# Ranking the nodes by a histogram on TensorE in place of 49 counts on ScalarE

### What is the reference?

```python
# x: (6250, 128); src, dst: 206250 edges, dst sorted; edge_attr_64: (206250, 64)
def layer0(x):                                   # two rounds of graph convolution
    deg  = segment_sum(ones, dst, num_segments=6250)
    norm = rsqrt(max(deg, 1))[src] * rsqrt(max(deg, 1))[dst]
    h = relu(segment_sum((x @ W1)[src] * norm, dst) + b1)
    h = relu(segment_sum((h @ W2)[src] * norm, dst) + b2)
    return (x + h) * 0.5
def layer1(x):
    agg = segment_sum(edge_attr_64, dst)
    h = concatenate([x, agg, u[0] for every node])
    h = leaky_relu(h @ w1 + c1); h = leaky_relu(h @ w2 + c2)
    return h @ w3 + c3
x = x + layer0(relu(layernorm(x)))
x = x + layer1(relu(layernorm(x)))
```

### What was edited?

The heads are loaded as 55 x 25 in place of 1 x 1375. VectorE splits each head into its low seven bits and the rest and makes a one-hot matrix of each. TensorE multiplies the two in 25 accumulating matmuls, which gives the histogram of the heads over the nodes (128 x 49). VectorE makes a running sum over the 49 columns in six steps, and two f32 matmuls (a lower triangle, and all ones) give each node's rank among the heads. ScalarE writes all 49 columns of `row_i` and `cnt` at once, and the gathers wait for that once. Their buffer grows from 28 to 42 rows. The 49 activations of L627 go. The recounts stay. Four masks, one of them new, are now made after the one-hot matrices, and the histogram and the running sum stand in VectorE's queue ahead of `arel`, from which the first unit's one-hot matrix comes.

```diff
@@ -61,7 +61,7 @@
 AK = 512 // AH
 TURNS = AT // (AQ * AU)
 TA, TB_, TC_, TC = 2, 3, 7, 7
-RB = 4
+RB = 6
 CR = 3
 GB = 5
 SPLIT = [(k, min(GB, HI - k)) for k in range(0, HI, GB)]
@@ -76,6 +76,9 @@
 SB = 7
 SR = 150
 NSR = E // SR
+HP = 55
+HC = NSR // HP
+SCAN = 64
 FAR = 1e6
 CLIP = 1000
 SC1 = 4096.0
@@ -202,8 +205,6 @@
 
         with ExitStack() as pre:
             adst = sb("adst", [AH, 2, AE], I32, pre)
-            heads_i = sb("heads_i", [1, NSR], I32, pre)
-            heads = sb("heads", [1, NSR], F32, pre)
         with ExitStack() as pre:
             src_i = sb("src_i", [P, EC + 1], I32, pre)
             dst_i = sb("dst_i", [P, EC + 1], I32, pre)
@@ -219,16 +220,22 @@
 
         with ExitStack() as ph:
             rows = sb("rows", [P, RB * SB, SR], I32, ph)
-            cmp = sb("cmp", [P, CR, NSR], F16, ph)
             again = sb("again", [P, CR, SR], F16, ph)
-            heads_b = sb("heads_b", [P, NSR], I16, ph)
+            heads_i = sb("heads_i", [HP, HC], I32, ph)
+            split_i = sb("split_i", [HP, 2, HC], I32, ph)
+            split = sb("split", [HP, 2, HC], F16, ph)
+            head_lo = sb("head_lo", [HP, HC, P], F16, ph)
+            head_hi = sb("head_hi", [HP, HC, HI], F16, ph)
+            hist = sb("hist", [P, HI], F32, ph)
+            scan = sb("scan", [P, 2, SCAN + HI], F32, ph)
+            lower = sb("lower", [P, P], F32, ph)
+            square1 = sb("square1", [P, P], F32, ph)
             qlpad = sb("qlpad", [P, PADC * 2], F32, ph)
             rel = sb("rel", [P, P], F32, ph)
             below = sb("below", [P, P], F32, ph)
             corner = sb("corner", [P, P], F32, ph)
             tgt = sb("tgt", [P, HI], F32, ph)
             cnt = sb("cnt", [P, HI + 1], F32, ph)
-            sign = sb("sign", [P, HI], F32, ph)
             sign2 = sb("sign2", [P, HI], F32, ph)
             cnt2 = sb("cnt2", [P, HI], F32, ph)
             half = sb("half", [P, 1], F32, ph)
@@ -264,11 +271,11 @@
 
             tp = ps("tp1", [P, 2, 512], ph)
             agg_p = ps("agg_p", [P, AS, 512], ph)
-            heads_p = agg_p[:, :, :].rearrange("p b n -> p (b n)")
             small_p = ps("small_p", [P, 2, 512], ph)
             next_p = small_p[:, 0, 0:HI]
             mx_p = small_p[0:1, 0, 64:64 + HI]
-            norm_p = ps("norm_p", [P, 1], ph)
+            count_p = ps("count_p", [P, 512], ph)
+            hist_p, rank_p, norm_p = count_p[:, 0:HI], count_p[:, 64:64 + HI], count_p[:, 128:129]
             last_p = small_p[0:1, 0, 256:256 + AT]
             firstT_p, nextT_p, disT_p = (small_p[0:HI, 1, k * P:(k + 1) * P] for k in range(3))
             start_p = small_p[0:TP, 1, 3 * P:3 * P + FETCHES]
@@ -287,8 +294,8 @@
             s_heads = sem("s_heads", ph)
             s_heads_f = sem("s_heads_f", ph)
             s_heads_p = sem("s_heads_p", ph)
-            s_heads_b = sem("s_heads_b", ph)
-            s_counted = sem("s_counted", ph)
+            s_ranked = sem("s_ranked", ph)
+            s_scan = sem("s_scan", ph)
             s_row_f = sem("s_row_f", ph)
             s_rows_i = sem("s_rows_i", ph)
             s_rows = [sem(f"s_rows{b}", ph) for b in range(HI // SB)]
@@ -350,7 +357,7 @@
                                  ).then_inc(s_adst, 16)
                     sp.dma_start(adst[0:1, 0, :], dst[0:AE].rearrange("(q e) -> q e", q=1)).then_inc(s_adst, 16)
                     sp.dma_start(adst[AH - 1:AH, 1, :], dst[E - AE:E].rearrange("(q e) -> q e", q=1)).then_inc(s_adst, 16)
-                    sp.dma_start(heads_i[:, :], dst.rearrange("(a r c) -> a r c", a=1, c=SR)[:, :, 0]
+                    sp.dma_start(heads_i[:, :], dst.rearrange("(p r c) -> p r c", p=HP, c=SR)[:, :, 0]
                                  ).then_inc(s_heads, 16)
                     sp.dma_start(base_i[:, 1:AT], dst[AE - OVER:E].rearrange("(a t e) -> a t e", a=1, e=AE)[:, :, 0]
                                  ).then_inc(s_base, 16)
@@ -386,7 +393,11 @@
             def _(pool):
                 nc.gpsimd.iota(rel[:, :], [[1, P]], base=0, channel_multiplier=-1,
                                allow_small_or_imprecise_dtypes=True).then_inc(s_iota, 1)
-                nc.gpsimd.memset(ones[:, :], 1.0).then_inc(s_iota, 1)
+                nc.gpsimd.iota(iota_lo[:, :], [[1, P]], base=0, channel_multiplier=0,
+                               allow_small_or_imprecise_dtypes=True).then_inc(s_iota, 1)
+                nc.gpsimd.memset(scan[:, :, :], 0.0).then_inc(s_iota, 1)
+                nc.gpsimd.memset(square1[:, :], 1.0).then_inc(s_iota, 1)
+                nc.gpsimd.memset(ones[:, :], 1.0)
                 nc.gpsimd.iota(tgt[:, :], [[P, HI]], base=0, channel_multiplier=1,
                                allow_small_or_imprecise_dtypes=True).then_inc(s_targets, 1)
                 nc.gpsimd.memset(hot[:, :, :], 0.0).then_inc(s_const, 1)
@@ -402,21 +413,18 @@
                 nc.gpsimd.memset(from_i[:, 1:AROUNDS], 0).then_inc(s_const, 1)
                 nc.gpsimd.memset(from_i[:, 0:1], TURNS - 1).then_inc(s_const, 1)
                 nc.gpsimd.memset(cnt[:, HI:HI + 1], float(E)).then_inc(s_targets, 1)
-                nc.gpsimd.memset(half[:, :], NSR / 2.0 - 1.0).then_inc(s_targets, 1)
+                nc.gpsimd.memset(half[:, :], -1.0).then_inc(s_targets, 1)
                 nc.gpsimd.memset(qlpad[:, 0:PADC * 2:2], FAR).then_inc(s_pads, 1)
                 nc.gpsimd.memset(qlpad[:, 1:PADC * 2:2], 0.0).then_inc(s_pads, 1)
                 nc.gpsimd.iota(iota_mv[:, :], [[1, HI], [HI, PN]], base=0, channel_multiplier=0,
                                allow_small_or_imprecise_dtypes=True)
-                nc.gpsimd.iota(iota_lo[:, :], [[1, P]], base=0, channel_multiplier=0,
-                               allow_small_or_imprecise_dtypes=True)
                 nc.gpsimd.iota(pcode[:, :], [[MV * TP, FETCHES]], base=0, channel_multiplier=MV,
                                allow_small_or_imprecise_dtypes=True)
 
+                pool.wait_ge(s_rows_i, 1)
                 for k in range(HI):
-                    if k % SB == 0:
-                        pool.wait_ge(s_rows_i, k // SB + 1)
-                    if k % SB == 0 and k >= RB * SB:
-                        pool.wait_ge(s_recounted, k - (RB - 1) * SB)
+                    if k >= RB * SB:
+                        pool.wait_ge(s_recounted, k - RB * SB + 1)
                     nc.gpsimd.indirect_dma_start(
                         out=rows[:, k % (RB * SB), :], out_offset=None, in_=dst.rearrange("(r c) -> r c", c=SR),
                         in_offset=bass.IndirectOffsetOnAxis(ap=row_i[:, k:k + 1], axis=0)).then_inc(s_rows[k // SB], 16)
@@ -479,23 +487,36 @@
 
                 nc.vector.memset(h[:, HI - 1, :], 0.0).then_inc(s_pad, 1)
                 dve.sem_inc(s_moved, AS * AQ)
-                dve.wait_ge(s_iota, 1)
+                dve.wait_ge(s_heads, 16)
+                ch.step(nc.vector.tensor_scalar(split_i[:, 0, :], heads_i[:, :], P - 1, None, ALU.bitwise_and))
+                ch.link(nc.vector.tensor_scalar(split_i[:, 1, :], heads_i[:, :], 7, None, ALU.logical_shift_right))
+                ch.link(nc.vector.tensor_copy(split[:, :, :], split_i[:, :, :]))
+                dve.wait_ge(s_iota, 4)
+                for hot_h, t, width in ((head_lo, 0, P), (head_hi, 1, HI)):
+                    nc.vector.tensor_tensor(hot_h[:, :, :], iota_lo[0:HP, 0:width].unsqueeze(1).to_broadcast([HP, HC, width]),
+                                            split[:, t, :].unsqueeze(2).to_broadcast([HP, HC, width]), ALU.is_equal
+                                            ).then_inc(s_heads_f, 1)
+                nc.vector.tensor_scalar(lower[:, :], rel[:, :], 0.5, None, ALU.is_ge)
                 nc.vector.tensor_scalar(below[:, :], rel[:, :], -1.0, None, ALU.is_equal)
                 nc.vector.tensor_scalar(corner[:, :], rel[:, :], float(P - 1), None, ALU.is_equal)
                 nc.vector.tensor_scalar(ident[:, :], rel[:, :], 0.0, None, ALU.is_equal).then_inc(s_iota, 1)
                 ch.step(nc.vector.memset(inv[:, :], 1.0 / SC1))
-                dve.wait_ge(s_heads, 16)
-                nc.vector.tensor_copy(heads[:, :], heads_i[:, :]).then_inc(s_heads_f, 1)
+                ch_s = Chain(dve, s_scan)
+                dve.wait_ge(s_heads_p, 1)
+                ch_s.step(nc.vector.tensor_copy(hist[:, :], hist_p[:, :]))
+                ch_s.link(nc.vector.tensor_copy(scan[:, 0, SCAN:SCAN + HI], hist_p[:, :]))
+                for j in range(6):
+                    a, b, d = scan[:, j % 2, :], scan[:, (j + 1) % 2, :], 1 << j
+                    ch_s.link(nc.vector.tensor_tensor(b[:, SCAN:SCAN + HI], a[:, SCAN:SCAN + HI],
+                                                      a[:, SCAN - d:SCAN + HI - d], ALU.add))
                 dve.wait_ge(s_adst, 64)
                 dve.wait_ge(s_const, 8)
                 ch.link(nc.vector.tensor_copy(base_q[:, :], adst[:, :, 0]))
                 for t in range(2):
```

(44 more changed lines are left out.)

### Where does the old version spend its time?

The page is one execution under the profiler, slowest core; times in us unless marked ns, Lnnn a source line. Parts: engine busy times, 40 slices in busy tenths (PEclk is TensorE's granted clock), DMA queues, the critical chain, the costliest instruction groups (busy, mean ns, idle before and its releaser), DMA issues. The chain is left out here.

```text
span 1222.7 us, 29850 instructions
## 1 busy us (share of the span) xinstructions
PE 1083.6 (89%) x9678; PEld 703.1 (58%) x9679; DVE 716.5 (59%) x1164; ACT 600.6 (49%) x1353; POOL 283.1 (23%) x195
## 2 busy tenths in 40 slices
PE   4888999867999999999999966399999999999966
PEld 2778989866666666666666633354444444444421
DVE  4447775539999999999999719122222323323331
ACT  3989245507888888888888805012121121221221
POOL 3656101634961222222322014000000000000000
PEclk9988999985999999999999989699999999999986
DMA  6987899700565555555555599587788877777400
GB/s 220 309 290 260 298 301 307 239 17 16 185 200 191 191 191 191 191 191 191 191 191 191 187 283 369 179 243 225 251 246 253 253 240 226 234 227 227 154 9 9
DMA packets 227114, 255.86 MB, mean 209 GB/s; under 512 B 14106, under 2 KB 192399, under 8 KB 226920
## 3 DMA queue, kind: packets, MB, share of 16 engines
q1 hardware_dynamic: 112244, 147.77, 37.8%
q10 hardware_dynamic: 109828, 96.49, 24.5%
q0 software_dynamic: 4976, 10.71, 2.7%
HBM read 164.95 MB, written 90.00 MB: 209 GB/s over the span
## 5 line engine op out<-in xcount | busy, mean ns | idle before, releaser
L977 ACT CAST adj_all<-win_p 128x392 f32 x784 | 340.3, 499 | 55.1 <-issue 33.4
L1027 PEld LDWEIGHTS win_p<-adj_all,st 128*128 128x128 f16 x3136 | 215.1, 101 | 144.8 <-ACT adj_all L977 29.2
L1027 PE MATMUL win_p<-adj_all,st 128*128 128x98 f16 x3136 | 257.1, 213 | 22.7 <-ACT adj_all L977 17.1
L926 DVE TENSOR_TENSOR st<-iota_lo,code 128x2048 f16 x196 | 243.2, 1241 | 16.7 <-ACT code L966 9.0
L1586 PE MATMUL dense_p_b<-adj_all,g_hi 128*128 128x512 f16 (+1 forms) x637 | 231.6, 371 | 17.9 <-issue 17.5
L1042 PE MATMUL dense_p<-adj_all,g_hi 128*128 128x448 f16 x686 | 241.1, 352 | 1.3 <-DVE total L937 0.7
L1042 PE MATMUL dense_p<-adj_all,g_lo 128*128 128x448 f16 x686 | 241.7, 352 | 0.0
L1586 PE MATMUL dense_p_b<-adj_all,g_lo 128*128 128x512 f16 (+1 forms) x637 | 231.6, 371 | 0.0
L743 PE MATMUL agg_p<-ahot,arows 128*64 128x64 f32 x3240 | 204.9, 227 | 23.7 <-issue 15.6
L743 PEld LDWEIGHTS agg_p<-ahot,arows 128*64 128x64 f32 x3240 | 200.3, 142 | 28.6 <-issue 28.2
L926 DVE TENSOR_TENSOR adj_all<-iota_mv,code 128x1568 f16 x196 | 192.3, 981 | 0.0
(11 more groups left out here) (189 smaller groups left out, 902.0 us busy)
## 6 DMA issues: line engine op xcount, KB each, us to landing
adj_d<-adj_all ACTq DMA_DIRECT2D x14, 5488.0 KB, 19.5
adj_all<-adj_d SPq DMA_DIRECT2D x11, 6272.0 KB, 23.7
arows<-in_edge_attr_dram SPq DMA_DIRECT2D x45, 960.0 KB
adj_all<-adj_d ACTq DMA_DIRECT2D x1, 6272.0 KB, 35.7
disb<-dis_d SPq DMA_DIRECT2D x24, 256.0 KB, 5.4
arows<-in_edge_attr_dram SPq DMA_DIRECT2D x9, 640.0 KB
h<-in_x_dram ACTq DMA_DIRECT2D x4, 768.0 KB
hT_d<-hT ACTq DMA_DIRECT2D x12, 256.0 KB, 6.0
```

The source lines that it names most:

```text
L926: ins = nc.vector.tensor_tensor(hot[:, bass.ds((b * BG + j) % 2, 1), u, :, :] .rearrange("p a w (n t) -> p (a w) n t", t=2), iota[:, :].re ...
L977: nc.scalar.copy(adj[:, bass.ds(b % 2, 1), :, bass.ds(j * GN + k * WN, WN)] .rearrange("p b h d -> p (b h) d"), win_p[:, k % 4, 0:WP * MV] ...
L1027: ins = nc.tensor.matmul(win_p[:, k % 4, 0:WP * MV] .rearrange("p (h c t) -> p h c t", c=WP, t=PN)[:, :, c, :], st[:, odd, k // UW, pair, ...
```

### What were the times without the change?

| | before |
|---|---|
| median of 3 runs | 1233.54 us |
| the profiled execution's own time | 1224.38 us |
| its span | 1222.7 us |
| TensorE busy (matmul) | 1083.6 us, 89% |
| VectorE busy | 716.5 us, 59% |
| ScalarE busy | 600.6 us, 49% |
| GpSimd busy | 283.1 us, 23% |
| mean granted TensorE clock | 0.945 |
| last unit sum of the first stage ends | about 262 us |
| first adjacency block multiplied (L1027) | 275.75 us |

### What did the forecast say?

The prediction took the first stage's 54 units, a chain of TensorE, VectorE's one-hot matrices and loads, as the bound. 1233.5 + 2 for the start, 0 for the stalls, gave 1235 us, between 1222 and 1250.

### What happened to the run time?

Change in run time: +2.4%.

| | before | after |
|---|---|---|
| median (10 runs each) | 1235.88 us | 1262.37 us |
| lowest to highest | 1223.86 to 1248.83 | 1259.17 to 1266.89 |
| profiled execution's own time | 1224.38 us | 1262.38 us |
| its span | 1222.7 us | 1260.7 us |
| ScalarE busy | 600.6 us | 531.0 us |

The ratio is 1.0243, with a 95% interval of 1.0206 to 1.0280: the kernel became slower by 2.4%. (The two medians alone are 26.5 us, or 2.1%, apart; the two profiled runs are 38.0 us apart, because the profiled run of before is one of its quickest.) ScalarE did lose its 69.6 us of work.

A forecast was written before the change was run, and what follows sets the result against it.

The forecast's parts named there:

- ScalarE's counts were not on the path: ScalarE's 49 counts of 1.43 us, 69.8 us busy, lie outside the first-stage chain; removing them gains nothing on the path.
- The first unit starts 1 to 3 us later: Start of TensorE's first-stage units: added VectorE work less the removed f32 passes over the heads; 2 us in the sum.
- VectorE's work on the heads: Ahead of `arel`: split, one-hot matrices, masks, histogram and small steps add 6 to 7 us; TensorE's 4.92 us of passes go.
- The two stalls of before: TensorE's trickles at about 53 and 91 us, 23.2 us together, probably stay, each changing by a few microseconds; counted as 0.
- The other side: Strongest opposite outcome: the second stall falls behind the last gather and vanishes, taking about 8.5 us off, giving 1227 us.
- The loads of `x` and of the edges: These loads come about 10 us earlier, which changes no total.

### Why was the prediction wrong?

The forecast was 1235 us, no change to speak of, between 1222 and 1250 us; the kernel came out at 1262.37 us, 2.4% slower. The main cause: with the search done at once, nothing paces GpSimd's 49 indirect gathers any more. They follow each other from 26.7 to 89.9 us, mostly one in 1.25 us, and from 37 to 96 us TensorE issues one or a few matmuls in 0.7 to 2.8 us in place of one in 0.06 us. VectorE's instructions are held with TensorE's: it sits idle for 53.8 us ahead of adding the second unit, although that unit's 60 matmuls were issued by 60 us. With the same gathers spread over the units, two to each, and nothing else edited, the stall went and the kernel took 1221.49 us.

- **ScalarE's counts were not on the path: right.** 69.6 us of ScalarE's work went and nothing came of it. GpSimd's wait for the degrees after the last gather only grew, from 51.7 to 126.1 us.
- **The first unit starts 1 to 3 us later: right, but by luck, as two errors cancelled.** It starts 2.70 us later (29.06 against 26.36 us), behind VectorE's work on the heads, which was put at 6 to 7 us and took 12.7 us (7.30 to 20.04 us). Its two one-hot matrices were put at 1.9 and 0.8 us from another f16 comparison (1.24 us for 128 x 2048) and took 3.48 and 1.42 us, and the split took 4.14 us, beside GpSimd's fill of `agg`. Against that stood what the sum had left out: the heads, now on 55 partitions in place of one, landed at 7.30 us and not at 13.03 us. The running sum of six steps took 1.44 us, close to the 0.25 us each that was forecast.
- **The two stalls of before stay and may change by a few microseconds, so 0 in the sum: this is the step that failed.** VectorE's idle time ahead of stalled units went from 23.2 to 62.2 us. I had seen that TensorE trickled while gathers ran and that the gathers would now run without a pause, and still took both stalls over at about their old length. The length is given by how long the gathers run without a pause. Before, the counts on ScalarE released seven gathers at a time and so cut the run in pieces: with pauses of 4.12, 6.97 and 4.64 us between the batches, and GpSimd slowed to one gather in about 1.7 us where VectorE was at work. The change took the pauses away.
- **The other side was seen as faster only** (the second stall vanishing, 1227 us). The side on which the run of gathers grows into one stall of its own length was not priced. It could have been: the first trickle of before begins at 53.24 us and ends at 67.54 us, 2.2 us after the end of a batch (65.35 us), and the second ends 1.3 us after the end of another (96.76 us). An end that twice falls on the end of the gathers, for 49 gathers of 1.25 us on end, gives up to 61 us.
- **The stalls of before are the same thing.** With the gathers of the kernel before spread over the units as well, both went, although TensorE's loop turns back at the same places. That kernel measured 1.6% below the kernel before (ratio 0.9840, 0.9795 to 0.9885), but its profiled run was no quicker than that of before (1225.98 against 1224.38 us), as `x` came later and TensorE waited 11.55 us for it; what the two stalls cost is not shown. The Trainium skill says in "Runtime: NRT & Kernel Launch", section "Instruction fetch mechanics", that a taken branch to code that isn't at hand makes an engine wait for it; by that rule the stalls would have stayed here, and the long stall after the change begins in the second unit, before any loop has turned.
- **What of a gather does it.** Plain transfers of the same shape, from ScalarE and from GpSimd, with all DMA engines busy, left TensorE at full speed from 46 to 84 us. Indirect gathers of 4 bytes in a row, 0.01 MB in all, brought the trickle for 30 us. These small gathers too came one in 1.25 us. The loads of `x` and of the edges have no part: with them behind the search the kernel took 1264.47 us. It isn't the clock either, which fell to 0.50 after the trickle had begun.
- **It isn't TensorE alone.** In the run with the plain transfers ahead, 49 short operations of VectorE met the start of the gathers' stall: they took 6.34 us in place of 3.32 us and started at 105.51, 106.26 and 106.96 us, where TensorE's matmuls started at 105.52, 106.27 and 106.99 us. ScalarE's recounts, 0.4 us apart at first, came up to 2.8 us apart after 43 to 51 us of gathers. GpSimd went on at one gather in 1.25 us.

What remains open is what inside the chip the three engines wait for: the profile names no releaser, and no run here looks below the instruction. Beside the 4-byte gathers the trace has no packet on a queue of kind "instruction" between 43 and 74 us, so the trickle there does not go along with instruction transfers that the trace shows. Nor is it known how few gathers on end are safe; two to a unit of 3.5 us gave no trickle, three in a row at the end of that run gave a short one. And it is open why the kernel before varied from 1223.86 to 1255.28 us, while the four runs with its gathers spread, on one chip, lay between 1224.60 and 1227.62 us.

### What carries over to other kernels?

A faster producer can be a loss when what it released was being paced by its slowness: ask what will run without a pause once the wait is gone. Spread indirect gathers of GpSimd over the units of TensorE with waits, also where TensorE and VectorE have nothing to do with them, and see that the loads behind them don't then come too late (that took back 12 of 54 us here). An "issue" wait of TensorE inside an accumulation is to be set beside the timelines of GpSimd and VectorE before it is called noise. And an engine that the list of waits shows as waiting for a unit may itself be held: count whether the unit was already done.

### What did the runs show that I had not expected?

- Indirect gathers issued every 1.25 us slow TensorE to one matmul or a few in 0.7 to 2.8 us, mostly from 3 to 10 us after the first one (18.6 us in the kernel before, where the first nine came 1.75 us apart) until 1 to 7 us after the last, with 600 as with 4 bytes for each partition, while plain transfers at 44 packets in a microsecond on the same queue do nothing to it. VectorE is slowed at the same instants, ScalarE only after 43 us of gathers or more.
- The stall may hold itself up, which no run tests: VectorE idles in it, and GpSimd's gathers, at one in about 1.7 us beside a working VectorE, then go at one in 1.25 us. In the kernel after the one gather of the stall that took 2.21 us (at 41.41 us) began beside VectorE's one one-hot matrix there (41.27 us).
- 1375 single elements landed at 7.30 us when spread over 55 partitions, and at 13.03 us on one.
